# An own order for the head of a cross-attention kernel: maxima on VectorE, key remainders on GpSimd, the query stack on ScalarE

**Trace summary.** One profiled execution on the slowest core, in us unless ns is written; L12 is line 12 of the kernel. 1 busy time (PEld: TensorE's weight loads), 2 busy tenths in 40 slices (PEclk: granted clock), 3 DMA queues, 4 the chain that ended last, 5 costly groups with the idle time before them and its releaser, 6 DMA issues.

```text
span 551.3 us, 15883 instructions
## 1 busy us (share of the span) xinstructions
PE 502.3 (91%) x5678; PEld 391.6 (71%) x5678; DVE 428.4 (78%) x752; ACT 376.1 (68%) x707; POOL 322.3 (58%) x289
## 2 busy tenths in 40 slices
PE   3887999899987998999889999998999897789997
PEld 3455768776885687868766778677867786665796
DVE  6798388788874887888756896989678869968774
ACT  3564877887785777877767788778877785326511
POOL 7484856785676566855775578557855775400000
PEclk8998999999998999999989999999999999999999
DMA  8948842214220514051303222323231310000000
GB/s 206 237 109 209 239 113 58 61 31 124 59 59 12 127 34 93 20 136 37 87 14 87 58 64 65 90 55 72 55 102 43 82 46 1 2 1 2 1 1 20
DMA packets 25197, 40.14 MB, mean 73 GB/s; under 512 B 4528, under 2 KB 9392, under 8 KB 25136
## 3 DMA queue, kind: packets, MB, share of 16 engines
q1 hardware_dynamic: 25136, 39.23, 28.9%
HBM read 13.79 MB, written 0.26 MB: 25 GB/s over the span
## 4 chain that ended last, share of the span: by engine, by line
PE 72%; DVE 16%; issue 6%; DMA 2%; ACT 2%; SPq 1%; DVEq 0%; POOL 0%; ACTq 0%
PE bank L1028 12%; PE bank L1043 11%; PE bank L1057 9%; PE bank L1119 9%; PE bank L1103 9%; PE bank L1104 8%; PE bank L1129 4%; DVE max_part L684 3%; PE bank L1314 3%; DMA v<-in_ctx_tail 2%; DVE v L722 2%; DVE q_both L731 2%; DVE q_both L728 1%; PE bank L1322 1%; PE bank L1259 1%
## 5 line engine op out<-in xcount | busy, mean ns | idle before, releaser
L477 POOL TENSOR_TENSOR probs_lo<-probs,probs_hi 128x512 f16<-128x512 f32 x244 | 285.2, 1180 | 144.0 <-ACT probs_hi L530 130.0
L525 ACT ACTIVATE probs<-bank 128x512 f32<-128x512 f32 x256 | 153.4, 599 | 82.6 <-PE bank L1104 61.9
L684 DVE TENSOR_REDUCE max_part<-bank 128x1 f32<-128x512 f32 x256 | 165.5, 683 | 14.9 <-PE bank L1057 14.9
L1103 PE MATMUL bank<-q_both,k_st 128*128 128x256 f16 x512 | 128.2, 277 | 21.4 <-DVE q_both L738 15.5
L530 ACT ACTIVATE probs_hi<-bank 128x512 f16<-128x512 f32 x232 | 138.5, 597 | 0.0
L1104 PE MATMUL bank<-q_both,k_st 128*128 128x256 f16 x512 | 128.1, 276 | 0.0
L1119 PE MATMUL bank<-v,probs_hi 128*128 128x129 f16 x1024 | 100.5, 222 | 6.1 <-DVE probs_hi L818 6.1
L1119 PEld LDWEIGHTS bank<-v,probs_hi 128*128 128x128 f16 x1024 | 77.1, 99 | 31.8 <-DVE probs_hi L818 9.3
L1057 PE MATMUL bank<-k_hi,q_pad 128*128 128x512 f16 x256 | 94.6, 379 | 1.7 <-DVE max_part L684 1.3
L1129 PE MATMUL bank<-v,probs_lo 128*128 128x65 f16 x1024 | 71.6, 193 | 0.6 <-POOL probs_lo L477 0.4
L1103 PEld LDWEIGHTS bank<-q_both,k_st 128*128 128x128 f16 x512 | 50.3, 98 | 28.5 <-DVE q_both L738 12.0
(11 more groups left out here) (177 smaller groups left out, 781.2 us busy)
## 6 DMA issues: line engine op xcount, KB each, us to landing
k_st<-k_hi SPq DMA_DIRECT2D x128, 128.0 KB, 2.4
k_st<-k_lo SPq DMA_DIRECT2D x64, 128.0 KB, 2.4
kv_raw<-in_w_kv SPq DMA_DIRECT2D x9, 256.0 KB, 2.7
w_sb<-in_w SPq DMA_DIRECT2D x1, 1280.0 KB, 12.7
q_raw<-in_w_q SPq DMA_DIRECT2D x9, 128.0 KB, 2.5
probs<-in_ctx_main SPq DMA_DIRECT2D x2, 512.0 KB, 7.2
probs<-in_ctx_tail SPq DMA_DIRECT2D x4, 256.0 KB, 9.0
v<-in_ctx_main SPq DMA_DIRECT2D x2, 512.0 KB, 11.9
```

The source lines that it names most:

```text
L477: pool.tensor_tensor(probs_lo[:, t % PROBS, :], probs[:, t % PROBS, :], probs_hi[:, t % PROBS, :], ALU.subtract).then_inc(lo_ready, 1)
L525: act.activation(probs[:, t % PROBS, :], score_b[t % 2][:, :], ACT.Exp).then_inc(probs_ready, 1)
L684: dve.tensor_reduce(max_part[:, j % 4, j // 4:j // 4 + 1], banks[j % len(banks)][:, :], AX_X, ALU.max).then_inc(max_taken, 1)
L1103: pe.matmul(o, k_st[:, one, sl], q_stack(odd)[:, one, :], start=True, stop=False)
```

**Old kernel.**

| what | value |
|---|---|
| time, median of 3 runs | 550.81 us (547.9 to 552.45) |
| the profiled execution's own time | 553.05 us |
| its span in the profile | 551.3 us |
| busy: TensorE / VectorE / ScalarE / GpSimd | 91% / 78% / 68% / 58% of the span |
| chain that ended last | TensorE 72%, VectorE 16%, issue 6% |
| first score product of pair 0 | at 51.13 us |

**Computes.**

```python
def reference(x, ctx, ...):
    x = x + cross_attention(layernorm(x), ctx, Wq, Wk, Wv, Wo, bo)   # 16 heads of 64, softmax over 4096 keys
    x = x + self_attention(layernorm(x), w_attn, w_proj)             # 16 query heads of 16, one key/value head, causal
    x = x + expert_layer(layernorm(x), router_w, router_b, w1, w3, w2, ...)  # 2 of 8 routed experts, 2 shared
    return x                                                         # x: 256 x 256, ctx: 4096 x 192, float32

def cross_attention(x, context, Wq, Wk, Wv, Wo, bo):
    q, k, v = heads(x @ Wq), heads(context @ Wk), heads(context @ Wv)
    attn = softmax(einsum('bhid,bhjd->bhij', q, k) * 64 ** -0.5)
    return einsum('bhij,bhjd->bhid', attn, v).transpose(...).reshape(...) @ Wo + bo
```

**Modification.** The order of the head is written out for each engine. VectorE keeps the maxima and the main context remainders; all eight key remainders go to GpSimd, between the context tails. Copies start with chunk 0 and go round all eight `probs` buffers instead of four. ScalarE stacks the queries and writes one of the two rows of maxima. Values 0 to 5 are made in the head and their remainders by GpSimd (before: 0 to 6 on GpSimd, 7 on VectorE); groups 6 and 7 are made behind steps 1 and 3 of pair 0, with remainders on VectorE. TensorE runs keys two chunks ahead of the maxima. The cases for the head in the `prepare` functions of VectorE and TensorE, and constants that nothing uses now, are gone (not shown); VectorE's bodies for one partial maximum and for the last maxima became the functions `part_max` and `maxima`, unchanged.

```diff
...
-POOL_K, POOL_V = 3, 7
-COPIES = 4
+POOL_V = 6
 A1, B1, A2, B2 = range(4)
...
         def copy_buffer(m):
-            return probs[:, PROBS - COPIES + m % COPIES, :]
+            return probs[:, m % PROBS, :]
         def wait_copy_used(engine, m):
-            if m < CHUNKS - POOL_K:
-                engine.wait_ge(k_lo_ready, POOL_K + m + 1)
+            if m < CHUNKS:
+                engine.wait_ge(k_lo_ready, m + 1)
             else:
-                engine.wait_ge(v_lo_ready, POOL_K + m - CHUNKS + 1)
+                engine.wait_ge(v_lo_ready, m - CHUNKS + 1)
...
             const(pool.memset(k_st[0:1, B2, :].bitcast(F32), MAX_UNITS))
-            for j in range(1, RESTACKS):
-                sl = tokens(RESTACK * j, RESTACK)
-                _, tail = raw_chunk(j)
-                pool.wait_ge(ctx_loaded[j], 48)
-                pool.wait_ge(ctx_hi_ready, 2 * j + 2)
-                pool.tensor_tensor(ctx_st[HD:P, sl], tail[HD:P, :], ctx_st[HD:P, sl],
-                                   ALU.subtract).then_inc(ctx_pool_lo, 1)
-                pool.wait_ge(ctx_pool_lo, j)
-                if j == 2:
-
-                    const(pool.memset(diag4[:, :, :], 0.0))
-                    const(pool.affine_select(out=diag4[:, :, :], in_=diag4[:, :, :], compare_op=ALU.is_ge,
-                                             fill=MASKED, base=0, pattern=[[0, 4], [-1, P]], channel_multiplier=1))
-
             const(pool.memset(head_rows[:, :], 1.0))
...
             const(pool.memset(minus_half[:, :], -0.5))
             const(pool.memset(base_e[:, :], float(np.e)))
-
+            const(pool.memset(diag4[:, :, :], 0.0))
+            const(pool.affine_select(out=diag4[:, :, :], in_=diag4[:, :, :], compare_op=ALU.is_ge,
+                                     fill=MASKED, base=0, pattern=[[0, 4], [-1, P]], channel_multiplier=1))
+
+            def split_tail(j):
+                sl = tokens(RESTACK * j, RESTACK)
+                _, tail = raw_chunk(j)
+                pool.wait_ge(ctx_loaded[j], 48)
+                pool.wait_ge(ctx_hi_ready, 2 * j + 2)
+                pool.tensor_tensor(ctx_st[HD:P, sl], tail[HD:P, :], ctx_st[HD:P, sl],
+                                   ALU.subtract).then_inc(ctx_pool_lo, 1)
+                pool.wait_ge(ctx_pool_lo, j)
+
+            def keys_lo(c):
+                pool.wait_ge(copied, c + 1)
+                sl = tokens(CHUNK * c, CHUNK)
+                pool.tensor_tensor(k_lo[:, sl], copy_buffer(c), k_hi[:, sl], ALU.subtract).then_inc(k_lo_ready, 1)
+                pool.wait_ge(k_lo_ready, c + 1)
+
+            for j in range(1, RESTACKS):
+                split_tail(j)
+                keys_lo(2 * j - 2)
+                keys_lo(2 * j - 1)
             wait_ctx_split(pool, RESTACKS - 1)
             const(pool.memset(v[:, :, :, 2 * HD:2 * HD + 1], 1.0))
-            for m in range(CHUNKS - POOL_K + POOL_V):
-                c, g = POOL_K + m, POOL_K + m - CHUNKS
-                pool.wait_ge(copied, m + 1)
-                if g < 0:
-                    pool.wait_ge(k_lo_ready, c)
-                    sl = tokens(CHUNK * c, CHUNK)
-                    pool.tensor_tensor(k_lo[:, sl], copy_buffer(m), k_hi[:, sl], ALU.subtract).then_inc(k_lo_ready, 1)
-                    pool.wait_ge(k_lo_ready, c + 1)
-                else:
-                    pool.tensor_tensor(v_part(g, 0), copy_buffer(m).rearrange("p (t n) -> p t n", n=HD), v_part(g, HD),
-                                       ALU.subtract).then_inc(v_lo_ready, 1)
-                    pool.wait_ge(v_lo_ready, g + 1)
+            keys_lo(CHUNKS - 2)
+            keys_lo(CHUNKS - 1)
+            for g in range(POOL_V):
+                pool.wait_ge(copied, CHUNKS + g + 1)
+                pool.tensor_tensor(v_part(g, 0), copy_buffer(CHUNKS + g).rearrange("p (t n) -> p t n", n=HD),
+                                   v_part(g, HD), ALU.subtract).then_inc(v_lo_ready, 1)
+                pool.wait_ge(v_lo_ready, g + 1)
+
             def step(p, t, first=False):
...
             def copy(m, psum):
-                if m == 0:
-                    wait_ctx_split(act, 1)
-                if m >= COPIES:
-                    wait_copy_used(act, m - COPIES)
+                if m == 0 or m == PROBS // 2:
+                    wait_ctx_split(act, m // (PROBS // 2))
+                if m >= PROBS:
+                    wait_copy_used(act, m - PROBS)
                 act.activation(copy_buffer(m), psum[:, :], ACT.Copy, scale=1.0 / W_SCALE).then_inc(copied, 1)
-            def prepare(n, t, former=True):
-                if K_STEP <= t < K_STEP + CHUNKS:
-                    c = t - K_STEP
-                    act.wait_ge(kv_ready, n * (CHUNKS + GROUPS) + c + 1)
-                    if former:
-                        act.wait_ge(restacked[c // 2], n * 96)
-                        act.wait_ge(max_ready, n * MAXES)
-                    act.activation(k_hi[:, tokens(CHUNK * c, CHUNK)], kv_b[c % 2][:, :], ACT.Copy,
-                                   scale=1.0 / W_SCALE).then_inc(k_hi_ready, 1)
-                    if not former and c >= POOL_K:
-                        copy(c - POOL_K, kv_b[c % 2])
-                steps = V_STEPS if former else V_STEPS_FIRST
-                if t in steps:
-                    values(n, steps.index(t), former)
+            def keys(n, c, former=True):
+                act.wait_ge(kv_ready, n * (CHUNKS + GROUPS) + c + 1)
+                if former:
+                    act.wait_ge(restacked[c // 2], n * 96)
+                    act.wait_ge(max_ready, n * MAXES)
+                act.activation(k_hi[:, tokens(CHUNK * c, CHUNK)], kv_b[c % 2][:, :], ACT.Copy,
+                               scale=1.0 / W_SCALE).then_inc(k_hi_ready, 1)
+                if not former:
+                    copy(c, kv_b[c % 2])
...
                 act.activation(v_part(g, HD), kv_group(g), ACT.Copy, scale=1.0 / W_SCALE).then_inc(v_hi_ready, 1)
                 if not former and g < POOL_V:
-                    copy(CHUNKS - POOL_K + g, kv_b[g % 2])
+                    copy(CHUNKS + g, kv_b[g % 2])
+
+            def prepare(n, t):
+                if K_STEP <= t < K_STEP + CHUNKS:
+                    keys(n, t - K_STEP)
+                if t in V_STEPS:
+                    values(n, V_STEPS.index(t))
+
+            def stack_first(half):
+                to = q_stack(0)
+                if half == 0:
+                    act.wait_ge(q_taken, 2)
+                    act.wait_ge(consts, QK_CONSTS)
+                    act.copy(to[0:HD, A1:B2 + 1:2, :], q_nat[0:HD, :, :]).then_inc(q_stacked, 1)
+                    act.copy(to[HD:P, B1:B2 + 1:2, :], q_nat[HD:P, :, :]).then_inc(q_stacked, 1)
+                else:
+                    act.copy(to[HD:P, A1, :], q_nat[0:HD, 0, :]).then_inc(q_stacked, 1)
+                    act.copy(to[0:HD, B1, :], q_nat[HD:P, 0, :]).then_inc(q_stacked, 1)
             split_ctx(0)
             split_ctx(1)
-            for t in range(HEAD, TILES):
-                prepare(0, t, False)
-                if t in (K_STEP + 1, K_STEP + 2):
-                    split_ctx(t - K_STEP + 1)
+            for j in range(2, RESTACKS):
+                keys(0, 2 * j - 4, False)
+                keys(0, 2 * j - 3, False)
+                split_ctx(j)
+            for c in range(CHUNKS - 4, CHUNKS):
+                keys(0, c, False)
+                if c < CHUNKS - 2:
+                    stack_first(c - CHUNKS + 4)
+            for g in range(POOL_V):
+                values(0, g, False)
+            act.wait_ge(rows_ready, 1)
+            act.wait_ge(q_stacked, 4)
+            act.copy(q_stack(0)[0:1, B2, :], max_b[0][0:1, 0:N]).then_inc(q_stacked, 1)
             for t in range(HEAD):
-                if t == PROBS - COPIES:
-                    act.wait_ge(v_lo_ready, POOL_V)
+                if t < POOL_V:
+                    act.wait_ge(v_lo_ready, t + 1)
+                else:
+                    act.wait_ge(k_lo_ready, CHUNKS)
                 step(0, t, True)
+                if t == 1:
+                    values(0, GROUPS - 2, False)
+                if t == 3:
+                    values(0, GROUPS - 1, False)
             with act.Fori(0, PAIRS - 1) as i:
...
             split_ctx(0)
             split_queries(0, False)
-            for t in range(K_STEP, TILES):
-                if t in CTX_STEPS:
-                    split_ctx(CTX_STEPS.index(t) + 1)
-                prepare(0, t, former=False)
-            dve.wait_ge(consts, QK_CONSTS)
-            stack_queries(0, 0)
-            stack_rows(0, 0)
+            split_ctx(1)
+            for c in range(CHUNKS):
+                if c in (2, 3):
+                    split_ctx(c)
+                for j in range(4 * c, 4 * c + 4):
+                    part_max(0, j, False)
+            maxima(0, False)
+            dve.wait_ge(rows_ready, 1)
+            dve.wait_ge(q_stacked, 4)
```

(96 more changed lines are left out.)

**Effect.** Faster: a run takes 0.89% less time than it did.

The changed kernel took 547.54 us (median of 20 runs, 544.48 to 551.02) against 552.59 us for the kernel before (20 runs, 547.9 to 558.05): a ratio of 0.9911 with a 95% interval of 0.9885 to 0.9938, some 5 us faster. The profiled span fell from 551.3 to 544.7 us.

A forecast was written before the change was run, and what follows sets the result against it. VectorE was taken to bound the head: its work summed from 19.2 to 46.1 us, a gain of about 5 us; with value groups and clock roughly cancelling, this gave 545.6 us, range 541.8 to 550.0.

The forecast's parts named there:

- The head's gain reached the end nearly whole: Behind the first score the chain is mostly TensorE's, so the head's gain of about 5 us should arrive nearly whole.
- VectorE sets the pace up to the first score: Head, up to 51.13 us: VectorE hardly pauses from 22.29 us; its summed work would end at 46.1 us.
- Waits of the two context remainders for GpSimd: VectorE in the head: 3 us more allowed for a busier GpSimd, on top of 2.4 us for two context remainders.
- Waits for TensorE: VectorE in the head: 0.5 us of waiting for TensorE in the sum.
- The start: VectorE in the head: maxima begin near 19.2 us, where it waited for context data.
- the end: End of VectorE's sum for the head: 0.4 us for the last two steps, 1 us for the rows.
- The clock against the value groups: First eight steps: two value groups (2.2 us TensorE, about 1 us ScalarE) roughly cancel against a clock perhaps staying full.
- The way to the other side: Head: GpSimd delays the last context chunk by some 4 us, value groups run at half clock (2 x 2.2 us): 552 us.

**Why the prediction was right.**

**The outcome and its main cause.** Forecast were 545.6 us from 550.81 us (a gain of 5.2 us); measured were 547.54 us against 552.59 us in the same series, a ratio of 0.9911 (0.9885 to 0.9938). The head's gain reached the end nearly whole, as forecast: 5.16 us at the first score, 5.52 us at the first product of the next pair's queries, 5.67 us at the self-attention. The main cause is the query stack's move from VectorE to ScalarE. On VectorE it stood behind the last maxima, and TensorE had nothing left to do but wait for it. That move alone, made in the old kernel, brought the next pair's queries from 60.88 to 57.24 us, 3.64 of the whole change's 5.52 us, and a ratio of 0.9929 (0.9898 to 0.9961). With it alone undone in the new kernel, 4.8 us of the head's gain were lost in the trace, and the ratio was 0.996 (0.9919 to 1.0).

**VectorE sets the pace up to the first score: true of the kernel before, and after the change only up to about 33 us.** The prediction added up VectorE's work and put the first score at 46.1 us; it came at 45.97 us. That it came so close is in part luck, since four terms were off and cancelled. Waits of the two context remainders for GpSimd were put at 3 us on top of 2.4 us of work; together the two took 3.05 us (1.84 and 1.21), so the waits were 0.6 us: less than before, where the same two took 4.28 us (1.23 and 3.05). Waits for TensorE were put at 0.5 us; from the first maximum on they were 0.22, 0.47, 0.61 and 0.61 us, 1.9 us in all, because TensorE's fixed order of max products and value groups now paces the last ten microseconds of the head. The start (19.71 instead of 19.2 us) and the end (1.86 us from the last maximum to the first score instead of 1.4) cost half a microsecond each.

**The clock against the value groups: right, for the first steps.** By first steps the time from the first score to the next pair's queries is meant. The prediction let two value groups that come on top there cancel against a clock that stays at full, and the steps went from 9.75 to 9.39 us. Each term was then taken alone. In the old kernel, idle products on TensorE in the 2.27 us gap before the first score kept the granted clock at 1.00 (2.4 GHz) instead of 0.50 (1.2 GHz), and the steps fell to 8.35 us: the clock is worth 1.4 us there. In the new kernel with both groups back in the head the steps took 8.40 us: the groups cost 1.0 us in the steps. The two account for the change of the steps (9.75 less 1.4 plus 1.0). Two limits belong to it. In the head the groups put the first score off by 1.18 us, so that in the trace their place is worth 0.2 to 0.5 us, and nothing that the times resolve (ratio 0.9913 against 0.9911). And the idle products alone brought no time (1.0007, 0.9977 to 1.0038; 1.4 us would be 0.9975): the price of the clock is that of the first steps in single traces, and the times do not show it.

**What the sum did not say.** The stack costs twice where it stands on VectorE. First its own time: of the four copies, the two that met a GpSimd subtraction took 1.10 us each, the first, begun just ahead of GpSimd's, 0.28 us and the last, behind them, 0.22 us; on ScalarE the four took 0.61, 0.61, 0.40 and 0.40 us in idle time, beside the same busy GpSimd. Second the gap: with the stack put back, TensorE stood idle for 3.46 us, its clock fell to 0.50, and the first steps, now with the two value groups at half clock, took 11.82 us. So 2.37 us in the head became 4.8 us behind the first steps. The prediction had the gap and the clock, but as a counterweight to the value groups, not as the second half of what the stack is worth.

The Trainium skill, "SBUF — State Buffer", section "SBUF: two separate sides", says that VectorE and GpSimd share a pair of SBUF ports as an exclusive lock, which VectorE needs in its two-port modes or with two SBUF inputs (then only against a GpSimd instruction that reads SBUF), and that ScalarE never waits for a port. The traces agree: in the kernel before, a context remainder with two SBUF inputs took 3.05 us where it met GpSimd's 2.12 us subtraction and 1.21 to 1.23 us elsewhere, a float16 copy of 64x512 took 1.10 instead of 0.28 us, and maxima read from PSUM kept their 0.6 us each beside GpSimd.

**The rest of the gain.** What the stack alone does not explain (5.52 less 3.64, 1.9 us) goes to the rest of the new order. In the profiled executions VectorE's last maximum ends 2.77 us earlier (44.11 instead of 46.88 us): 1.8 us are the three key remainders that GpSimd now takes, 1.2 us the shorter context remainders (3.05 instead of 4.28 us), and the waits stayed about even. The two value groups take 1.0 us of it back behind the first score. With three key remainders put back on VectorE the kernel lost 0.7 to 2.8 us in the trace, depending on which landing of the context is taken as the origin, and its ratio was 0.9947 (0.9916 to 0.9979), an interval that overlaps the change's. That this part helps is likely; neither that nor its size is settled by the times.

**The way to the other side** that the prediction named was that a busier GpSimd would hold up the last context chunk. GpSimd's third subtraction of context ran from 28.99 to 32.18 us, but TensorE then waited for a bank that VectorE had to free (until 32.64 us), not for the chunk. The delay did not reach the path.

**What to carry to other kernels.**

Look first at what stands alone between the last of a stage and the first of the next: work there that depends on nothing late (here the query stack, whose inputs were ready 30 us before) costs its whole time, and if TensorE's idle gap in front of the next stage lets the clock fall, it can cost as much again behind the gap (2.37 and 2.43 us here). Small copies beside a busy GpSimd were better put on an idle ScalarE than on VectorE (0.4 to 0.6 us each against up to 1.10 us). Before crediting a move of work from one side of a boundary to the other, price it on both sides: two value groups cost 1.0 us behind the first score and 1.2 us ahead of it.

**What the runs showed of the hardware.**

In front of the first score the granted clock fell in idle gaps of 2.27 us (to 0.50 at about 50.7 us, with the last dense products at 48.9 us) and 3.46 us (at about 48.0 us, TensorE idle since 46.0 us), and not in one of 1.09 us. TensorE worked from 51.13 and 49.46 us on, and the clock was back at about 57.5 and 54.8 us. But the length of the gap does not decide alone. Later in the traces, in front of a score product near 172 and one near 285 us, gaps of 2.77 and 2.58 us in the kernel before were followed by a clock of 0.50, while a gap of 2.53 us at the first of these places in the run with the stack put back, and one of 2.72 us at the second in the run with the key remainders put back, left it at 1.00. In the kernel before, the gap of 1.88 to 1.97 us in front of the first score of each of the seven later pairs left it at 1.00 as well. So gaps of 2.3 to 2.8 us were followed by a fall in some executions and not in others.

The landing of the context differed by up to 2.5 us between profiled executions (ScalarE began to split the third chunk at 21.14 to 23.63 us), as much as the effects looked for, so that a single span or time could not rank these kernels: durations between two marks on the chip could.
